# Turning more of the attention probabilities through VectorE and DRAM, with new instruction orders

**Trace summary.** One profiled execution on the slowest core, in us unless ns is written; L12 is line 12 of the kernel. 1 busy time (PEld: TensorE's weight loads), 2 busy tenths in 40 slices (PEclk: granted clock), 3 DMA queues, 4 the chain that ended last, 5 costly groups with the idle time before them and its releaser, 6 DMA issues.

```text
span 147.4 us, 3172 instructions; the slowest of 8 cores (145.2 to 147.4 us)
## 1 busy us (share of the span) xinstructions
PE 137.5 (93%) x1094; PEld 115.4 (78%) x1094; DVE 110.0 (75%) x230; ACT 90.3 (61%) x342; POOL 75.9 (51%) x77
## 2 busy tenths in 40 slices
PE   7889997999999799999999999999999999999960
PEld 7767885888999689885887979888878885888860
DVE  0529999689859687698979859889669886667560
ACT  3033663471549999898965993969889756012430
POOL 1653303501995899673057560438699990071330
PEclk9999999999999999999999999999999999999999
DMA  5999999999200000001928004927010012000215
GB/s 146 188 319 310 312 332 353 318 263 292 93 4 2 0 4 0 2 4 28 197 67 282 2 0 130 196 54 269 4 71 0 0 71 76 0 0 0 76 71 142
DMA packets 8223, 17.24 MB, mean 117 GB/s; under 512 B 1040, under 2 KB 1296, under 8 KB 7952
## 3 DMA queue, kind: packets, MB, share of 16 engines
q1 hardware_dynamic: 8208, 17.05, 40.0%
HBM read 12.85 MB, written 4.19 MB: 116 GB/s over the span
## 4 chain that ended last, share of the span: by engine, by line
PE 62%; ACT 9%; DMA 8%; DVE 7%; SPq 6%; POOL 3%; issue 2%; DVEq 0%; ACTq 0%
PE ps L649 46%; DMA w_raw<-in_w 8%; ACT probs L491 7%; PE ps L757 6%; SPq L414 5%; PE ps L774 4%; PE ps L746 4%; PE ps L671 2%; POOL probs L465 2%; DVE neg_max L554 2%; POOL w_lo L301 1%; DVE ctx_o L563 1%; DVE xn_t L569 1%; ACT q L512 0%; DVE probs L618 0%
## 5 line engine op out<-in xcount | busy, mean ns | idle before, releaser
L491 ACT ACTIVATE probs<-ps,neg_max 128x128 f32<-128x128 f32 x128 | 45.0, 401 | 5.4 <-DVE neg_max L554 5.4
L465 POOL TENSOR_TENSOR probs<-probs,rden 128x512 f32<-128x512 f32 x32 | 32.8, 1045 | 15.0 <-DVE rden L559 15.0
L491 ACT ACTIVATION_READ_ACCUMULATOR probs<-ps,neg_max 128x1 f32 x128 | 30.9, 241 | 0.0
L554 DVE TENSOR_REDUCE neg_max<-ps 128x4 f32<-128x512 f32 x32 | 20.3, 676 | 3.1 <-PE ps L746 3.1
L649 PE MATMUL ps<-xn_t,wq_hi 128*128 128x256 f32 x128 | 19.4, 284 | 0.1
L649 PE MATMUL ps<-wo_hi,ctx_o 128*128 128x512 f32 x64 | 17.1, 396 | 0.4 <-ACT ctx_o L499 0.2
L649 PEld LDWEIGHTS ps<-xn_t,wq_hi 128*128 128x128 f32 x128 | 16.5, 188 | 0.6 <-DVE probs_t L392 0.3
L649 PEld LDWEIGHTS ps<-wo_hi,ctx_o 128*128 128x128 f32 x64 | 11.6, 188 | 3.0 <-issue 0.8
L459 POOL TENSOR_TENSOR rstd<-ve,minus_half 128x1 f32<-128x1 f32 x8 | 5.0, 633 | 17.3 <-DVE ve L612 17.3
L757 PE MATMUL ps<-ident,probs 128*128 128x128 f32 x96 | 12.4, 274 | 0.2 <-POOL probs L465 0.2
L757 PEld LDWEIGHTS ps<-ident,probs 128*128 128x128 f32 x96 | 10.8, 141 | 1.3 <-DVE x_sb L601 0.4
(11 more groups left out here) (104 smaller groups left out, 297.9 us busy)
## 6 DMA issues: line engine op xcount, KB each, us to landing
w_raw<-in_w SPq DMA_DIRECT2D x8, 256.0 KB, 8.9
x_sb<-in_x SPq DMA_DIRECT2D x4, 512.0 KB, 11.9
passed<-probs SPq DMA_DIRECT2D x8, 256.0 KB, 5.2
probs_t<-passed SPq DMA_DIRECT2D x2, 1024.0 KB, 5.9
out_y<-work SPq DMA_DIRECT2D x7, 256.0 KB, 2.5
w_raw<-in_w_t SPq DMA_DIRECT2D x4, 256.0 KB, 7.3
wk_raw<-in_wk_t SPq DMA_DIRECT2D x4, 256.0 KB, 8.7
wq_raw<-in_wq_t SPq DMA_DIRECT2D x4, 256.0 KB, 12.3
```

The source lines that it names most:

```text
L465: nc.gpsimd.tensor_tensor(unit(t, n), unit(t, n), by_row, ALU.mult).then_inc(norm_done, 1)
L491: last = nc.scalar.activation(unit(t, n)[:, :, i], scores, ACT.Exp, bias=neg_max[:, n, i:i + 1], accum_out=den[:, n, i:i + 1])
L554: nc.vector.tensor_reduce(neg_max[:, n], by_slot(ps[:, SCORE_BANKS[n % HG]]), AX.X, ALU.max, negate=True).then_inc(max_done, 1)
```

**Starting point.**

| what | value |
|---|---|
| median of 3 runs | 148.83 us (148.37 to 149.59) |
| the profiled execution, whole | 149.24 us |
| its span on the slowest core | 147.4 us (cores: 145.2 to 147.4) |
| TensorE matmuls (PE) busy | 137.5 us, 93% |
| VectorE (DVE) busy | 110.0 us, 75% |
| ScalarE (ACT) busy | 90.3 us, 61% |
| GpSimd (POOL) busy | 75.9 us, 51% |
| granted TensorE clock | 1.000 on the slowest core |

**Computes.**

```python
def attention(q, kv):                     # 16 heads of 32, 128 keys, width 512
    w_q, w_k, w_v = split(in_proj_weight, 3); b_q, b_k, b_v = split(in_proj_bias, 3)
    qh, kh, vh = heads(q @ w_q.T + b_q), heads(kv @ w_k.T + b_k), heads(kv @ w_v.T + b_v)
    attn = softmax(einsum('bhtd,bhsd->bhts', qh, kh) * 32 ** -0.5, axis=-1)
    return merge(einsum('bhts,bhsd->bhtd', attn, vh)) @ out_w.T + out_b

x = x + attention(layernorm(x), ctx_1024)                    # x: 4 x 2048 x 512, ctx_1024: 4 x 128 x 512
x = x + tanh(layernorm(x) @ weight @ aux_weight1 @ aux_weight2 + bias)
```

**Change tried.** The second halves of tiles 0, 1 and 2 join the list of moves. All 12 units of those halves, T.0.4 to T.0.7, T.1.4 to T.1.7 and T.2.4 to T.2.7 on TensorE and their copies, give way to 12 `tp` steps on VectorE and three moves on the sync queue. Of TensorE's 24 transposed units 12 stay: T.0.0 to T.0.3 and T.3.0 to T.3.7. One more copy changes hands: all copies but copy.3.7 are VectorE's. The order of loads and of all five engines is written anew. Among other things W.1.2 and W.1.3, the later queries of tile 0 and the transposes of tile 1's x no longer all stand ahead of S.0.0. No function changes.

```diff
 ORDER = {
     "tensor": """
-        ...
-        K.0.2 K.0.3 W.1.0 W.1.1 W.1.2 W.1.3 KT.0.0 Q.0.0 Q.0.1 XT.1.0 Q.0.2 Q.0.3 XT.1.1 S.0.0 Q.1.0 Q.1.1 Q.1.2
-        Q.1.3 XT.2.0 XT.2.1 S.0.1 V.0.0 T.0.0 T.0.1 Q.2.0 Q.2.1 T.0.2 S.1.0 T.0.3 T.0.4 T.0.5 T.0.6 Q.2.2 Q.2.3
-        T.0.7 X.0.0 S.1.1 X.0.1 XT.3.0 O.0.0 O.0.1 XT.3.1 S.2.0 Z.0.0 T.1.4 T.1.5 F.0.0 T.1.6 T.1.7 Q.3.0 Q.3.1
-        Q.3.2 X.1.0 X.1.1 S.2.1 Q.3.3 O.1.0 O.1.1 T.2.4 Z.0.1 S.3.0 Z.1.0 F.0.1 F.1.0 T.2.5 T.2.6 T.2.7 T.3.0 X.2.0
-        X.2.1 S.3.1 T.3.1 O.2.0 Z.1.1 O.2.1 F.1.1 T.3.2 T.3.3 T.3.4 T.3.5 T.3.6 T.3.7 X.3.0 X.3.1 Z.2.0 O.3.0 O.3.1
-        Z.2.1 F.2.0 Z.3.0 F.2.1 Z.3.1 F.3.0 F.3.1 F.3.2
+        ...
+        HOLD.0.2 HOLD.0.1 WH.0.0 W.0.0 WH.0.1 HOLD.0.0 W.0.1 WH.0.2 W.0.2 WH.0.3 W.0.3 XT.0.0 XT.0.1 W.1.0 W.1.1 K.0.0
+        K.0.1 K.0.2 K.0.3 Q.0.0 Q.0.1 KT.0.0 W.1.2 S.0.0 Q.0.2 XT.1.0 XT.1.1 Q.0.3 W.1.3 T.0.0 Q.1.0 S.0.1 T.0.1 T.0.2
+        Q.1.1 T.0.3 Q.1.2 XT.2.0 Q.1.3 XT.2.1 S.1.0 V.0.0 Q.2.0 Q.2.1 Q.2.2 X.0.0 S.1.1 XT.3.0 Q.2.3 XT.3.1 X.0.1 O.0.0
+        S.2.0 O.0.1 Q.3.0 Q.3.1 Q.3.2 S.2.1 Z.0.0 X.1.0 Q.3.3 F.0.0 X.1.1 Z.0.1 S.3.0 O.1.0 O.1.1 F.0.1 Z.1.0 S.3.1
+        F.1.0 T.3.0 X.2.0 X.2.1 T.3.1 T.3.2 O.2.0 O.2.1 Z.1.1 T.3.3 T.3.4 F.1.1 T.3.5 T.3.6 T.3.7 X.3.0 X.3.1 Z.2.0
+        O.3.0 O.3.1 Z.2.1 F.2.0 Z.3.0 F.2.1 Z.3.1 F.3.0 F.3.1 F.3.2
...
     "sync": """
-        move.1.0 store.0.0 move.2.0 store.0.1 store.1.0 store.1.1 store.2.0 store.2.1 store.3.0 store.3.1 store.3.2
-""",
+        move.0.1 move.1.0 move.1.1 move.2.0 store.0.0 move.2.1 store.0.1 store.1.0 store.1.1 store.2.0 store.2.1
+        store.3.0 store.3.1 store.3.2
+    """,
```

More of the change, by code:

```diff
@@ L62 @@
 LOADS = """
-w0.0 w1.0 w1.1 wk.3 w0.1 x0 w1.2 w0.2 wk.0 w0.3 w1.3 ctx w2.1 wk.1 w2.3 wk.2 w2.2 w2.0 x1 bk wq.0 wq.3 wq.2 wq.1
-wo.3 wo.0 wv.3 wv.0 x2 wo.2 wv.2 bo bv bq wv.1 bf wo.1 x3
+w1.0 w0.0 w0.1 w1.1 w1.2 x0 w0.2 w0.3 w1.3 w2.1 w2.0 w2.3 wk.3 w2.2 ctx wk.2 wk.0 wk.1 wq.2 wq.0 wq.3 wq.1 x1 bk wv.1
+wo.0 bq x2 wv.0 bo wo.1 bv x3 bf wo.3 wv.2 wv.3 wo.2
 """
@@ L67 @@
     "tensor": """
-        WH.0.0 W.0.0 HOLD.0.0 HOLD.0.1 WH.0.1 W.0.1 HOLD.0.2 WH.0.2 W.0.2 WH.0.3 W.0.3 XT.0.0 XT.0.1 K.0.0 K.0.1
-        K.0.2 K.0.3 W.1.0 W.1.1 W.1.2 W.1.3 KT.0.0 Q.0.0 Q.0.1 XT.1.0 Q.0.2 Q.0.3 XT.1.1 S.0.0 Q.1.0 Q.1.1 Q.1.2
-        Q.1.3 XT.2.0 XT.2.1 S.0.1 V.0.0 T.0.0 T.0.1 Q.2.0 Q.2.1 T.0.2 S.1.0 T.0.3 T.0.4 T.0.5 T.0.6 Q.2.2 Q.2.3
-        T.0.7 X.0.0 S.1.1 X.0.1 XT.3.0 O.0.0 O.0.1 XT.3.1 S.2.0 Z.0.0 T.1.4 T.1.5 F.0.0 T.1.6 T.1.7 Q.3.0 Q.3.1
-        Q.3.2 X.1.0 X.1.1 S.2.1 Q.3.3 O.1.0 O.1.1 T.2.4 Z.0.1 S.3.0 Z.1.0 F.0.1 F.1.0 T.2.5 T.2.6 T.2.7 T.3.0 X.2.0
@@ L73 @@
-        X.2.1 S.3.1 T.3.1 O.2.0 Z.1.1 O.2.1 F.1.1 T.3.2 T.3.3 T.3.4 T.3.5 T.3.6 T.3.7 X.3.0 X.3.1 Z.2.0 O.3.0 O.3.1
-        Z.2.1 F.2.0 Z.3.0 F.2.1 Z.3.1 F.3.0 F.3.1 F.3.2
-""",
-    "scalar": """
[L77 to L86, removed]
@@ L87 @@
-""",
-    "vector": """
[L89 to L105, removed]
@@ L106 @@
-""",
-    "gpsimd": """
[L108 to L113, removed]
@@ new lines @@
+        O.3.0 O.3.1 Z.2.1 F.2.0 Z.3.0 F.2.1 Z.3.1 F.3.0 F.3.1 F.3.2
+    """,
+    "scalar": """
+        hi.w1.0 hi.w0.1 hi.w1.1 hi.w0.2 hi.w0.3 hi.w1.3 hi.w2.1 hi.w2.0 hi.w2.3 fhi.0.0 fhi.0.1 fhi.0.2 fhi.0.3
+        hi.ctx.0 hi.wk.2 xhi.0.0 xhi.0.1 hi.wk.1 hi.wk.0 hi.wq.2 fhi.1.0 hi.wq.0 hi.wq.3 hi.wq.1 qbias.0.0 qbias.0.1
+        kscale.0.0 hi.wo.0 fhi.1.1 fhi.1.2 hi.wv.1 hi.wv.0 exp.0.0 qbias.0.2 exp.0.1 xhi.1.0 xhi.1.1 exp.0.2 exp.0.3
+        qbias.0.3 fhi.1.3 hi.wv.2 qbias.1.0 hi.wv.3 exp.0.4 exp.0.5 qbias.1.1 exp.0.6 exp.0.7 xhi.2.0 qbias.1.2 xhi.2.1
+        qbias.1.3 exp.1.0 exp.1.1 exp.1.2 exp.1.3 hi.wo.2 qbias.2.0 qbias.2.1 qbias.2.2 chi.0.0 exp.1.4 xhi.3.0 exp.1.5
+        chi.0.1 exp.1.6 xhi.3.1 exp.1.7 qbias.2.3 exp.2.0 exp.2.1 exp.2.2 exp.2.3 qbias.3.0 qbias.3.1 qbias.3.2 zhi.0.0
+        exp.2.4 chi.1.0 exp.2.5 exp.2.6 exp.2.7 chi.1.1 qbias.3.3 tanh.0.0 exp.3.0 exp.3.1 zhi.0.1 exp.3.2 exp.3.3
+        zhi.1.0 exp.3.4 tanh.0.1 tanh.1.0 chi.2.0 chi.2.1 exp.3.5 exp.3.6 exp.3.7 zhi.1.1 tanh.1.1 copy.3.7 chi.3.0
+        chi.3.1 zhi.2.0 zhi.2.1 tanh.2.0 zhi.3.0 tanh.2.1 zhi.3.1 tanh.3.0 tanh.3.1 tanh.3.2
@@ new lines @@
+    """,
+    "vector": """
+        hi.w0.0 lo.w1.0 lo.w0.1 hi.w1.2 xstat.0.0 lo.w0.2 xnorm.0.0 lo.w0.3 lo.w1.3 xnorm.0.1 lo.w2.0 lo.w2.3 hi.wk.3
+        flo.0.0 hi.w2.2 lo.w2.2 flo.0.1 flo.0.2 flo.0.3 lo.wk.3 lo.wk.2 lo.wk.1 lo.wk.0 xlo.0.0 xlo.0.1 lo.wq.0 lo.wq.3
+        lo.wq.1 xstat.1.0 kbias.0.0 xnorm.1.1 xnorm.1.0 flo.1.0 xstat.2.0 flo.1.1 max.0.0 flo.1.2 max.0.1 xnorm.2.0
+        max.0.2 max.0.3 xnorm.2.1 rec.0.0 lo.wv.0 xlo.1.0 xlo.1.1 xstat.3.0 rec.0.1 copy.0.0 rec.0.2 flo.1.3 rec.0.3
+        max.0.4 max.0.5 copy.0.1 rec.0.4 max.0.6 max.0.7 copy.0.2 rec.0.5 lo.wv.2 copy.0.3 rec.0.6 tp.0.4 tp.0.5
+        rec.0.7 tp.0.6 xlo.2.0 tp.0.7 max.1.0 max.1.1 max.1.2 xlo.2.1 max.1.3 hi.wo.3 rec.1.0 rec.1.1 vals.0.0 tp.1.0
+        hi.wo.1 rec.1.2 xnorm.3.1 rec.1.3 tp.1.1 lo.wo.1 tp.1.2 max.1.4 max.1.5 max.1.6 clo.0.0 rec.1.4 tp.1.3 xlo.3.0
+        rec.1.5 max.1.7 clo.0.1 tp.1.4 rec.1.6 tp.1.5 xlo.3.1 res.0.0 rec.1.7 tp.1.6 max.2.0 tp.1.7 max.2.1 max.2.2
+        ystat.0.0 max.2.3 rec.2.0 rec.2.1 res.0.1 tp.2.0 tp.2.1 rec.2.2 ynorm.0.0 ystat.0.1 rec.2.3 max.2.4 tp.2.2
+        tp.2.3 max.2.5 max.2.6 rec.2.4 zlo.0.0 max.2.7 rec.2.5 clo.1.0 tp.2.4 rec.2.6 ynorm.0.1 tp.2.5 arg.0.0 rec.2.7
+        clo.1.1 max.3.0 tp.2.6 tp.2.7 max.3.1 max.3.2 rec.3.0 max.3.3 res.1.0 ystat.1.0 zlo.0.1 ynorm.1.0 rec.3.1
+        res.1.1 arg.0.1 max.3.4 rec.3.2 zlo.1.0 rec.3.3 ystat.1.1 max.3.5 arg.1.0 res2.0.1 copy.3.0 clo.2.0 clo.2.1
+        copy.3.2 rec.3.4 max.3.6 max.3.7 res.2.0 rec.3.5 copy.3.1 rec.3.6 rec.3.7 res.2.1 copy.3.3 zlo.1.1 ystat.2.0
+        ystat.2.1 copy.3.4 arg.1.1 copy.3.5 copy.3.6 ynorm.2.0 res2.1.1 clo.3.0 clo.3.1 zlo.2.0 res.3.0 ystat.3.0
+        res.3.1 ystat.3.1 zlo.2.1 arg.2.0 arg.2.1 zlo.3.0 res2.2.1 zlo.3.1 arg.3.0 arg.3.1 arg.3.2 res2.3.1 res2.3.2
@@ new lines @@
+    """,
+    "gpsimd": """
+        lo.w0.0 lo.w1.1 lo.w1.2 xrstd.0.0 lo.w2.1 lo.ctx.0 lo.wq.2 xrstd.1.0 lo.wo.0 bias.0.0 xrstd.2.0 norm.0.0
+        lo.wv.1 norm.0.1 norm.0.2 norm.0.3 lo.wv.3 norm.0.4 xrstd.3.0 norm.0.5 norm.0.6 norm.0.7 xnorm.3.0 bias.0.1
+        norm.1.0 norm.1.1 norm.1.2 norm.1.3 lo.wo.2 bias.1.0 lo.wo.3 norm.1.4 norm.1.5 norm.1.6 norm.1.7 norm.2.0
+        norm.2.1 yrstd.0.0 norm.2.2 norm.2.3 bias.1.1 yrstd.0.1 norm.2.4 norm.2.5 norm.2.6 norm.2.7 res2.0.0 bias.2.0
+        bias.2.1 norm.3.0 yrstd.1.0 norm.3.1 norm.3.2 norm.3.3 res2.1.0 yrstd.1.1 bias.3.0 norm.3.4 ynorm.1.1 norm.3.5
+        norm.3.6 norm.3.7 bias.3.1 yrstd.2.0 yrstd.2.1 ynorm.2.1 yrstd.3.0 ynorm.3.0 yrstd.3.1 ynorm.3.1 res2.2.0
+        res2.3.0
```

**Estimate beforehand.** The prediction took TensorE to bound the kernel: 148.8 us, less 6.2 us of removed transposes, plus 2 us of new stalls, near 144.5 us, with 141.0 to 149.0 us as the range.

**After the run.** The edit cost 9.6% of the run time.

| | before | after |
|---|---|---|
| median | 148.87 us | 163.20 us (161.95 to 164.21) |
| ratio of after to before | | 1.096, 95% interval 1.083 to 1.110 |
| span of the slowest core, profiled | 147.4 us | 160.5 us (cores: 156.8 to 160.5) |
| granted TensorE clock, mean of a core | 0.993 to 1.000 | 0.834 to 0.843 |
| TensorE matmuls busy | 137.5 us | 150.4 us |

What follows compares the result with a forecast made beforehand.

Steps and rivals of the forecast that it cites:

- 6.2 us less of TensorE work: TensorE: 12 of 24 units of probability transposes removed, at 0.52 us each, freeing 6.2 us.
- 2 us of new stalls: TensorE waiting for late moves: about 2 us in all beyond the stalls of the kernel before.
- the granted clock of TensorE, which the forecast took as a constant: TensorE's matmuls: busy 137.5 us of the 147.4 us span, at the full granted clock.
- forecast 25: Moved half, from its scores S to X: 25 us of softmax work, turn and move.
- forecast 21: TensorE between S.0.1 and X.0.1, tile 0's second half: roughly 21 us of other work.
- forecast 13: Move through DRAM: some 13 us from the last block transpose to usable data.
- 25 us of latency against 21, 23 and 25 of other work: Second halves of tiles 0, 1, 2: 25 us from S to X against TensorE's other work between them.
- the discount from 6 to 2: Stalls put at about 2 us, as S.1.0 and S.2.0 wait for exponentials anyway, hiding some of the gap.
- The forecast's own opposite case: Five moves queue on the sync queue, new ones 3 us late each: 9 us stalls, about 151.5 us; slower by over 1%: 0.12.
- ten copies fewer: ScalarE: ten of its copies at 614 ns go, 6.1 us.
- 7 were forecast: VectorE: 12 block transposes of about 0.7 us gained, two copies lost, some 7 us more on 110 us.

**Why the prediction was wrong.**

Predicted was 144.5 us (141 to 149): 6.2 us less of TensorE work, as 12 of its 24 units of probability transposes go to VectorE and three moves through DRAM, and 2 us of new stalls. Measured were 163.2 us against 148.9 before. The main cause is that TensorE's granted clock fell to 0.81; the second is that the moves come late, which costs about as much as the transposes saved once the clock stays up.

- **Main cause: the granted clock of TensorE, which the forecast took as a constant.** It read 1.00 before, and every duration was carried over at that clock. After the change it fell to 0.81 at about 25 us on all cores of the profiled run and stayed near it; the same 256 matmuls of scores kept TensorE busy for 9.4 us before and 11.7 after, and its whole busy time rose by 12.9 us for 48 matmuls fewer, while its idle time stayed at 10 us. In three executions of the changed kernel some cores kept 0.97 or more; from the slowest of these to the slowest core at 0.83 to 0.84 beside them it was 10 to 13 us. The same instructions with zeros as inputs took 153.3 us, and the unaltered changed kernel in a later timing 153.7 us, both without the lasting fall. So by these timings the clock costs 9.5 to 9.9 of the 14.3 us. No term and no rival of the forecast had it.
- **What makes the clock fall is open.** It fell 33 us before any new move was issued, so the moves are not the trigger; what sets it off must lie in the steps of the first 25 us or in the state of the chip. The new order of the first steps seems to raise the chance: on one chip the clock stayed low on a pair of cores in 3 of 8 executions of a kernel with the new order up to the key product and the old one behind it, in 0 of 4 with the old order up to there and the new one behind it, and in 0 of 9 of the kernel before. These are few executions. The chip or the time of the run matters as well: in the later timing the unaltered changed kernel met the low clock only in stretches and recovered. Which products of the start tip it stays open, since variants with other orders or zeroed weights ran where the changed kernel didn't fall, or had not been run. That data matter is not shown either: with zero inputs the clock stayed low in 0 of 4 executions, but the kernel with its data was not timed beside them. The Trainium skill, page "TensorE: Matmul & The Clock Gate", section "Seeing it yourself", has a peak-current limit at 13/16 that takes a whole die and depends on the data. The level, 0.8125, agrees with the 0.81 here; the whole die does not always, since pairs of cores fell alone, and the measurement decides; the part on the data no run here tests cleanly.
- **The stalls at the late moves were put at 2 us.** This step failed too, and at the full clock it alone turns the sign. With the transfers of the three new moves left out, and the orders otherwise those of the change behind an old start, the kernel took 147.2 us; the changed kernel took 153.7 and the kernel before 150.4 on the same chip. The moves cost 6.4 us there, at least as much as the 6.2 us of transposes that they replace. On the slowest core TensorE waited for them three times, 2.19, 1.44 and 2.15 us, 5.8 us together. The parts of the estimate were nearly right: with zero inputs X of tile 0's second half started 23.0 us after its scores (forecast 25), TensorE had 21.1 us of work from the start of those scores, 20.0 without them (forecast 21), and turn to landed data took 12.7 us (forecast 13). The forecast's own figures, 25 us of latency against 21, 23 and 25 of other work, give 4, 2 and 0 us, 6 in all. What failed was the discount from 6 to 2, on the ground that waits for exponentials would hide part of the gap. The sum of 6 is near the 5.8, the split over the three is not, so part of that nearness is luck. The forecast's own opposite case, 9 us of stalls and 151.5 us, named this cost with a queue of moves as its reason. Such crowding shows once: in the profile after the change the second new move took 16.5 us from its first issue at 80.28 to landed data at 96.76, and the next move's way in was issued at 89.62, while its way back was under way.
- **The two causes don't simply add.** In the profiled execution at 0.81 no core waited more than 2.5 us for moves, because TensorE's slower work fills the gaps: the forecast's 2 us of stalls looks right there, but only by luck. In the two profiles of the same instructions without the lasting fall the waits were 2.5 to 5.8 us a core.
- **The time is that of the slowest of eight cores, and late transfers spread the cores.** With zero inputs the cores spanned 144.7 to 151.8 us, before the change 145.2 to 147.4, and with the new transfers left out 142.7 to 145.2. The quickest core with zeros had 144.7 to 146.2 us over four executions, against 145.0 to 146.5 for the kernel before on that chip: even it gained next to nothing.
- **A half clock behind pauses was not foreseen, and matters little.** After a wait of 1.9 us TensorE ran at 0.50, 1.2 GHz, for about 6 us. Six spare multiplications in each of two waits brought every core to 0.988 or more, and the two quickest executions took 152.4 and 152.9 us against 152.8 and 153.6 without them, on another chip. Most of the price is the pause itself.
- **What held, and what was off beside it:** with zero inputs and the full clock TensorE's transposes of probabilities took 6.7 us where they had taken 12.4, and the scores of tile 0 began 6.9 us earlier (35.1 against 42.0 us). ScalarE has ten copies fewer, but its busy time went from 90.3 to 89.9 us only, and VectorE's rose by 2.6 us where 7 were forecast: the new lists also move other steps, among them ten of the high halves of weights (`hi`) from VectorE to ScalarE and three back, and of the 11 copies of ScalarE seven went to VectorE and four are gone, while one came back. Without the new transfers the gain over before was 3.1 us, half of the 6.2; where the other half is was not separated, as both kernels ran partly at 0.81 on that chip.

**What to carry to other kernels.**

A TensorE that is 93% busy on eight cores at full clock, as here, may lose that clock to a change: read the granted clock as an input that a change can move, give a fall to 0.81 a chance and a price (here 9.5 to 9.9 us of 150), and time on more than one chip and more than once before an order is called better or worse. Time the unaltered kernel beside each variant, or a variant that keeps its clock says nothing. A transfer that replaces engine work is paid where its latency doesn't fit between producer and consumer; add up the work between the two (here 21 us against 23) and count each shortfall in full, and on the slowest core.

**What the runs showed of the hardware.**

- The 0.81 level can take two neighbouring cores alone: 162.8 and 162.7 us at 0.84 beside six cores at 0.99 or more and 146.0 to 148.2 us.
- One kernel can be treated differently in two timings: 163.2 us with a clock of 0.83 to 0.84 on its slow cores in one, 153.7 us with 0.94 to 0.98 in another, where the kernel before went from 148.9 to 150.4. Whether the chip or the time made the difference is not known.
- The 0.81 can let go while TensorE stays busy: on one core it read 0.81 from 16 to 18 us and 1.00 from 22 to 24 us.
- With zeros instead of data the lasting 0.81 was in none of four executions, and 153.3 us is what this kernel took without it. That the zeros did it is not shown.
